# A transformer block with two expert layers: clears between the scatters, float32 up-projections from memory, and clamps and reciprocals on ScalarE

### Which function is being tuned?

```python
# attention (linear, 16 heads of 8)
qkv = x @ Wqkv.T + bqkv                    # rmsnorm and rotary embedding on q and k, then relu
vk  = einsum('bhlp,bhld->bhpd', [v,1], kf)
res = einsum('bhpd,bhld->bhlp', vk, qf); attn = res[..., :-1] / (res[..., -1:] + 1e-6)
x = x + rmsnorm(attn @ Wout.T + bout) * gout

# experts: 8 experts, each token goes to the best 2
scores = x @ Wr.T + br;  idx = top_k(scores + biases, 2);  val = softmax weights of the two, normalised
h = x @ Wl1[e] + bl1[e]                    # 128 -> 512
y = (silu(h[:256]) * h[256:]) @ Wl2[e] + bl2[e]
x = x + sum(val * y)

# mixing: a recurrence over the tokens, per channel
q = max(pp, u + k); y = (e^(pp-q) aa + e^(u+k-q) v) / (e^(pp-q) bb + e^(u+k-q))
q2 = max(pp + w, k); aa, bb, pp = e^(pp+w-q2) aa + e^(k-q2) v, e^(pp+w-q2) bb + e^(k-q2), q2
x = x + (sigmoid(xr @ Wr.T) * y) @ Wo.T

x = attention(layernorm(x)); x = experts(layernorm(x)); x = mixing(layernorm(x)); x = experts(layernorm(x))
```

### What was edited?

It does five things. Every scatter is followed by a clear of 64 float32 per partition on GpSimd (`space`), each to a place of its own; GpSimd waits for the last of such a series once, ahead of the first clear of the next series. The waits of `pace` are gone. The expert stages multiply in float32: four matmuls per tile instead of twelve, no split of tokens or weights, and ScalarE issues a DMA for each tile's up weights (256 KB) from memory into one of four buffers. The loop runs two tiles further ahead, in rounds of 12 tiles instead of 8, with 6 slots for tiles and results instead of 8 and three buffers for the gated values. In the mixing stage two clamps go from VectorE to ScalarE (as Relu), the reciprocal of the denominator becomes an inverse square root and a square on ScalarE, the layernorm's square root and reciprocal become one inverse square root on ScalarE, and VectorE computes the exponents before it takes the moments of the row.

```diff
-STEP = 8
+STEP = 12
+SLOTS = 6
+WSLOTS = 4
+GSLOTS = 3
+SPACER = 64
...
-            def pace(m, pair):
...
+            def space(at, count):
+
+                if at == 0:
+                    pool.wait_ge(spaced, 1)
+                    pool.sem_clear(spaced)
+                clear = nc.gpsimd.memset(spacer[:, at, :], 0.0)
+                if at == count - 1:
+                    clear.then_inc(spaced, 1)
...
                             nc.gpsimd.indirect_dma_start(
                                 queue_dram, bass.IndirectOffsetOnAxis(ap=place_i[s][:, at:at + 1], axis=0),
                                 hffn[s][c][:, j, :], None).then_inc(queued[s][c], 16)
+                            space(at, BT * TOPK)
...
                             nc.gpsimd.indirect_dma_start(
-                                result_dram, bass.IndirectOffsetOnAxis(ap=result_row[i][:, h:h + 1], axis=0),
-                                ytile[i][:, h, :], None, bounds_check=NO_RESULT - 1, oob_is_err=False).then_inc(y_stored[i], 16)
+                                result_dram, bass.IndirectOffsetOnAxis(ap=result_row[i % SLOTS][:, h:h + 1], axis=0),
+                                ytile[i % SLOTS][:, h, :], None, bounds_check=NO_RESULT - 1, oob_is_err=False).then_inc(y_stored[i % SLOTS], 16)
+                            space(i * XPARTS + h, STEP * XPARTS)
...
# ScalarE, experts
-                def weights(t, i, e):
-
-                    nc.scalar.activation(tile_up[i % 2][:, 0, :], up_hi[:, bass.ds(e * (2 * HID), 2 * HID)].bitcast(F32), ACT.Copy).then_inc(whi_ready, 1)
+                def weights(i, e):
+
+                    nc.scalar.dma_start(tile_up[i % WSLOTS][:], w_up[:, bass.ds(e * (2 * HID), 2 * HID)]).then_inc(tile_up_in[i % WSLOTS], 16)
...
# TensorE, experts
                     for h in range(2 * HCH):
-                        cols = slice(h * P, (h + 1) * P)
-                        hi, lo = (tile_up[at][:, part, cols] for part in range(2))
-                        nc.tensor.matmul(ps_up[at][:, h, :], hi, xt_parts[at][:, 0, :], start=True, stop=False)
-                        nc.tensor.matmul(ps_up[at][:, h, :], hi, xt_parts[at][:, 1, :], start=False, stop=False)
-                        last = nc.tensor.matmul(ps_up[at][:, h, :], lo, xt_parts[at][:, 0, :], start=False, stop=True)
+                        last = nc.tensor.matmul(ps_up[i % 2][:, h, :], tile_up[i % WSLOTS][:, h * P:(h + 1) * P], xt[i % 2][:],
+                                                start=True, stop=True)
...
+                def steps(n, left):
+
+                    e = read(mybir.EngineType.PE, tile_expert[0:1, bass.ds(n * STEP, STEP)], NE - 1)
+                    for i in range(STEP):
+                        if i + 2 < left:
+                            up(n, i + 2)
+                        if i + 4 < left:
+                            turn_x(n, i + 4)
+                        down(n, i, e[i])
...
# VectorE, plan: the low part of the weights
-                if f == FIRST:
-                    dve.wait_ge(hi_ready, 1)
-                else:
-                    dve.wait_ge(experts_in, 16 * (len(EXPERTS) + 1))
-                nc.vector.tensor_tensor(up_lo[:], up_raw, up_hi[:].bitcast(F32), ALU.subtract).then_inc(lo_ready, 1)
...
# ScalarE, mixing
                 act.wait_ge(past_expo, m)
-                nc.scalar.activation(expo[:, 2:4, :], expo[:, 2:4, :], ACT.Exp).then_inc(past_ex, 1)
+                nc.scalar.activation(expo[:, 2, :], gap_past, ACT.Relu, scale=-1.0)
+                nc.scalar.activation(expo[:, 3, :], gap_past, ACT.Relu).then_inc(clamped, 1)
+                act.wait_ge(clamped, 2 * m - 1)
+                nc.scalar.activation(expo[:, 2:4, :], expo[:, 2:4, :], ACT.Exp, scale=-1.0).then_inc(past_ex, 1)
...
+            def invert(row):
+
+                act.wait_ge(den_ready, row)
+                for c in range(HALVES):
+                    part = y_den[:, c * CHUNK:(c + 1) * CHUNK]
+                    nc.scalar.activation(part, part, ACT.Abs_reciprocal_sqrt).then_inc(root_ready, 1)
+                for c in range(HALVES):
+                    part = y_den[:, c * CHUNK:(c + 1) * CHUNK]
+                    act.wait_ge(root_ready, row * HALVES + (c + 1 - HALVES))
+                    nc.scalar.activation(part, part, ACT.Square).then_inc(inverted, 1)
...
                 if weighed:
                     weight(m - (BATCH - 2))
+                invert(m - BATCH)
...
# VectorE, mixing
-                settle(nc.vector.scalar_tensor_tensor(gap_past, top[:, before], w_sb[:, 0:1], ps_k, ALU.add, ALU.subtract))
-                nc.vector.tensor_scalar(expo[:, 2, :], gap_past, 0.0, None, ALU.min)
-                nc.vector.tensor_scalar(expo[:, 3, :], gap_past, -1.0, 0.0, ALU.mult, ALU.min).then_inc(past_expo, 1)
+                nc.vector.scalar_tensor_tensor(gap_past, top[:, before], w_sb[:, 0:1], ps_k, ALU.add, ALU.subtract).then_inc(past_expo, 1)
...
-                settle(nc.vector.scalar_tensor_tensor(y_den, e_r, 1.0, y_den, ALU.add, ALU.mult))
+                nc.vector.scalar_tensor_tensor(y_den, e_r, 1.0, y_den, ALU.add, ALU.mult).then_inc(den_ready, 1)
+
+            def divided(row):
+
                 for c in both:
                     part = slice(c * CHUNK, (c + 1) * CHUNK)
-                    settle(nc.vector.reciprocal(y_den[:, part], y_den[:, part]))
+                    dve.wait_ge(inverted, row * HALVES + (c + 1 - HALVES))
                     nc.vector.tensor_tensor(rwkv[:, part], y_num[:, part], y_den[:, part], ALU.mult).then_inc(rwkv_ready[c], 1)
...
                 if ahead:
                     scanned = maxima(m - (BATCH - 1))
+                divided(m - BATCH)
+                if ahead:
+                    exponents(m - (BATCH - 1), scanned)
                 for c in both:
                     dve.wait_ge(xres_ready[c], m)
                 moments(xres, stats2, moment2, var2_ready)
                 scales_for_experts(m)
-                if ahead:
-                    exponents(m - (BATCH - 1), scanned)
                 if two_ahead:
                     way_in_moments(m + 2)
```

More of the change, by code:

```diff
@@ L124, in program @@
         hmix = halves("hmix", [P, TPC, D])
-        xtiles = sb("xtiles", [P, STEP * XPARTS, ROW_W])
-        hffn = [halves("hffn", [P, TPC, ROW_W]), [xtiles[:, c * TPC:(c + 1) * TPC, :] for c in range(HALVES)]]
+        hffn = [halves(f"hffn{s}_", [P, TPC, ROW_W]) for s in range(2)]
         stats = halves("stats", [P, TPC, 6])
@@ L144, in program @@
             rotated = [rotated0, rotated1]
-        tile_up = [sb(f"tile_up{i}", [P, 2, 2 * HID], F32R) for i in range(2)]
+        tile_up = [sb(f"tile_up{i}", [P, 2 * HID]) for i in range(WSLOTS)]
         rope2 = sb("rope2", [P, TPC, 2 * D])
@@ L205, in program @@
         tile_expert = sb("tile_expert", [1, LOADED], I32)
-        xtile = [xtiles[:, i * XPARTS:(i + 1) * XPARTS, :] for i in range(STEP)]
-        result_row = [sb(f"result_row{i}", [P, XPARTS], I32) for i in range(STEP)]
-        ytile = [sb(f"ytile{i}", [P, XPARTS, D]) for i in range(STEP)]
+        xtile = [sb(f"xtile{i}", [P, XPARTS, ROW_W]) for i in range(SLOTS)]
+        result_row = [sb(f"result_row{i}", [P, XPARTS], I32) for i in range(SLOTS)]
+        ytile = [sb(f"ytile{i}", [P, XPARTS, D]) for i in range(SLOTS)]
         back_x = [qkv[c][:].rearrange("p j n -> p (j n)")[:, 0:TPC * TOPK * D].rearrange("p (m d) -> p m d", d=D) for c in range(HALVES)]
@@ L231, in program @@
         pair2 = lambda name, shape, dt: [sb(f"{name}{i}", shape, dt) for i in range(2)]
-        xt_parts = pair2("xt_parts", [P, 2, XROWS], F32R)
-        gated = pair2("gated", [P, HCH, XROWS], F32)
+        xt = pair2("xt", [P, XROWS], F32)
+        gated = [sb(f"gated{i}", [P, HCH, XROWS]) for i in range(GSLOTS)]
         tile_bias = [sb(f"tile_bias{i}", [P, 2 * HCH]) for i in range(STEP)]
[L237 to L240, removed]
+        expo = sb("expo", [P, 4, SEQ])
         final_x = ([a.rearrange("p (j d) -> p j d", d=D) for t in (rope_c, rope_s) for a in
@@ L321, in program @@
         FIRST, SECOND = 0, 1
-        N_TURN, N_WEIGHTS, N_UP, N_GATE, N_BACK = (XTILES + ahead for ahead in (3, 2, 1, 1, 0))
         PLACE_STEPS = 3
@@ L339, in read, with done, loaded, stored_before @@
                 skip_runtime_bounds_check_because="the table's entries are clamped where they are made")[1]
[L341 to L349, removed]
+        LAST = ROUNDS - 1
+        GATED_FIRST, YTILE_FIRST = 1, 2
+        def done(f, t):
+            return t + (1 + f * XTILES)
+        def loaded(f, n, slots, at):
+            return n * (16 * (STEP // slots)) + 16 * (f * (XTILES // slots) + at // slots + 1)
+        def stored_before(f, n, at):
+            return n * (16 * XPARTS * (STEP // SLOTS)) + 16 * (XPARTS * (f * (XTILES // SLOTS) + at // SLOTS) + 1)
         FIRST_USED = [(k_sb[:], consts), (wqkv_sb[:], w_qkv)]
@@ L400, in load, with reload @@
```

(150 more changed lines are left out.)

117 lines of the change are left out of this document (45 added, 72 removed).

### Where does the old version spend its time?

The page is one execution under the profiler, slowest core; times in us unless marked ns, Lnnn a source line. Parts: engine busy times, 40 slices in busy tenths (PEclk is TensorE's granted clock), DMA queues, the critical chain, the costliest instruction groups (busy, mean ns, idle before and its releaser), DMA issues.

```text
span 1355.5 us, 21163 instructions
## 1 busy us (share of the span) xinstructions
PE 861.5 (64%) x5110; PEld 704.8 (52%) x5111; DVE 915.6 (68%) x2976; ACT 660.6 (49%) x1788; POOL 629.2 (46%) x597
## 2 busy tenths in 40 slices
PE   3787877743087887778276666566432778786740
PEld 1565666643076877777133334333222767776740
DVE  5688877834465656555199999999953666555557
ACT  3676655622054444444566666565421444444435
POOL 3015444434545555555215555765434555555540
PEclk9778767865599889888577787776755998989985
DMA  7022222212232222222222222210183222222239
GB/s 221 16 59 79 78 74 74 65 57 63 71 82 69 75 67 73 72 60 58 78 62 68 83 84 91 76 64 22 39 239 79 76 70 73 70 71 69 64 95 312
DMA packets 144880, 111.79 MB, mean 82 GB/s; under 512 B 15779, under 2 KB 135724, under 8 KB 144464
## 3 DMA queue, kind: packets, MB, share of 16 engines
q1 hardware_dynamic: 126928, 77.58, 20.6%
q0 software_dynamic: 17920, 33.88, 7.9%
HBM read 62.84 MB, written 50.64 MB: 84 GB/s over the span
## 4 chain that ended last, share of the span: by engine, by line
PE 33%; DVE 30%; issue 13%; ACT 7%; POOL 5%; DMA 4%; another core or an unknown queue 4%; DVEq 2%; ACTq 1%; SPq 0%; POOLq 0%
PE banks L965 8%; PE banks L946 5%; PE banks L948 4%; POOL queue_dram L508 4%; PE banks L947 4%; DVE rope_c L1414 3%; PE banks L828 2%; PE banks L854 2%; DVE stats L1095 2%; PE banks L955 2%; PE banks L882 2%; DMA out<-xmid 1%; ACT gated L690 1%; PE banks L842 1%
## 5 line engine op out<-in xcount | busy, mean ns | idle before, releaser
L519 POOL DMA_INDIRECT result_dram<-ytile,result_row x288 | 285.1, 990 | 274.6 <-DVE ytile L1259 198.9
L508 POOL DMA_INDIRECT queue_dram<-hffn,place_i x192 | 223.8, 1166 | 203.9 <-DVE place_i L1177 119.4
L946 PE MATMUL banks<-xt_parts,tile_up 128*128 128x256 f32 x584 | 184.8, 316 | 90.9 <-DVE tile_up L1253 86.4
L1239 DVE SCALAR_TENSOR_TENSOR gated<-banks,tile_bias,gated 128x256 f32<-128x256 f32 x292 | 127.8, 479 | 102.7 <-ACT gated L690 80.9
L965 PE MATMUL banks<-wdown_sb,gated 128*128 x1152 | 167.9, 293 | 23.0 <-DVE gated L1239 22.7
L946 PEld LDWEIGHTS banks<-xt_parts,tile_up 128*128 128x128 f32 x584 | 118.8, 203 | 104.8 <-DVE xt_parts L1248 68.1
L947 PE MATMUL banks<-xt_parts,tile_up 128*128 128x256 f32 x584 | 172.2, 295 | 0.0
L948 PE MATMUL banks<-xt_parts,tile_up 128*128 128x256 f32 x584 | 172.0, 295 | 0.0
L690 ACT ACTIVATE gated<-banks,tile_bias 128x256 f32<-128x256 f32 x292 | 122.1, 471 | 100.6 <-PE banks L948 74.0
L965 PEld LDWEIGHTS banks<-wdown_sb,gated 128*128 128x128 f32 x1152 | 154.9, 208 | 26.6 <-issue 26.6
L696 ACT ACTIVATE xt_parts<-banks 128x256 fp32r<-128x256 f32 x150 | 58.0, 387 | 215.5 <-PE banks L955 177.3
(11 more groups left out here) (210 smaller groups left out, 2015.4 us busy)
## 6 DMA issues: line engine op xcount, KB each, us to landing
xtiles<-queue_dram SPq DMA_DIRECT2D x160, 130.0 KB
qkv<-result_dram SPq DMA_DIRECT2D x24, 512.0 KB, 4.3
x_dram<-xres SPq DMA_DIRECT2D x32, 256.0 KB
result_dram<-ytile,result_row POOLq DMA_INDIRECT x288
xin<-x SPq DMA_DIRECT2D x16, 256.0 KB
xold<-x SPq DMA_DIRECT2D x16, 256.0 KB
expo<-w_up SPq DMA_DIRECT2D x2, 2048.0 KB, 9.7
xin<-x_dram SPq DMA_DIRECT2D x16, 256.0 KB
```

The costliest lines, as they stand in the source:

```text
L508: nc.gpsimd.indirect_dma_start(queue_dram, bass.IndirectOffsetOnAxis(ap=place_i[s][:, at:at + 1], axis=0), hffn[s][c][:, j, :], None).then ...
L519: nc.gpsimd.indirect_dma_start(result_dram, bass.IndirectOffsetOnAxis(ap=result_row[i][:, h:h + 1], axis=0), ytile[i][:, h, :], None, boun ...
L946: nc.tensor.matmul(ps_up[at][:, h, :], hi, xt_parts[at][:, 0, :], start=True, stop=False)
L1239: last = nc.vector.scalar_tensor_tensor(gated[at][:, h, :], ps_up[at][:, HCH + h, :], tile_bias[(i + 1) % STEP][:, HCH + h:HCH + h + 1], g ...
```

### What were the times without the change?

| | before |
|---|---|
| time, median of 3 | 1347.24 us |
| profiled execution, its own time | 1357.32 us |
| its span | 1355.5 us, 21163 instructions |
| PE busy | 861.5 us, 64% |
| VectorE busy | 915.6 us, 68% |
| ScalarE busy | 660.6 us, 49% |
| GpSimd busy | 629.2 us, 46% |
| attention stage, about | 0 to 340 us |
| first expert stage, with its start, about | 340 to 650 us |
| mixing stage, about | 650 to 1000 us |
| second expert stage, with its start, about | 1000 to 1300 us |

### Faster or slower?

Slower: a run takes 4.0% more time than it did.

The kernel after takes 1403.0 us (median of 10 runs, 1395.75 to 1415.97), the kernel before 1350.37 us in the same comparison: a ratio of 1.0396, 95% interval 1.0354 to 1.0437. It is slower.

A forecast was written before the change was run, and what follows sets the result against it. Expert stages were held bound by a chain of weight copies and down matmuls, mixing by a loop through GpSimd. 1347 - 58 - 12 + 4 + 5 = 1286 us, lowered to 1282 for TensorE; range 1228 to 1322.

The forecast's parts named there:

- The attention rows I take as unchanged: Attention stage: the rows were taken to need the same time after the change; no saving or loss entered the sum.
- The way to the other side: Clears at 0.55 us or more: GpSimd sets 3.7 us a tile, mixing rows 8 us more, about 1395 us; slower: chance 0.05.
- TensorE was to run without holes, at 3.25 us a tile: Expert stages: without weight copies and looking two tiles ahead, 144 tiles at 3.25 us instead of 3.65 save about 58 us.
- the estimated 1.7 to 2.1: Expert stages: time in us for a tile's up matmuls as eight records of 256 columns, instead of twelve matmuls in 1.50.
- the estimated 3.1 to 3.5: Expert stages: us a tile on TensorE, from up matmuls, down matmuls, the turn and reading the expert table.
- The prediction's chain of copied weights and down matmuls: Expert stages before: up weights copied by VectorE and ScalarE hold TensorE; down matmuls hold VectorE; 3.65 us a tile.
- ten microseconds off VectorE would not come out: Mixing stage: VectorE loses two reciprocals and two clamps, some 10 of 40 us a row, with little expected in the time.
- the rows would be nearly equal: Mixing stage: 8 rows taken at plus 0.5 us each, 4 us in the sum.
- The loop through GpSimd: Mixing stage: scatters, four sums, next row's moments and placing take about 38.5 us a row without any removed work.
- The 12 us for the low part of the weights and the second load: Ahead of the stages: the weights' low part and the second 2 MB load fall away, saving about 12 us.

### Why was the prediction wrong?

The main cause of the loss is that the change took away `pace`, the waits between GpSimd's pairs of scatters in the attention stage. Without them GpSimd issues 16 indirect DMAs back to back, and while it does, TensorE's semaphores change up to 15 us after the matmuls that raise them; ScalarE, VectorE and then TensorE itself stand still. Taking `pace` out of the kernel before, with nothing else changed, made it 1400.35 us against 1349.66 us; putting it back into the kernel after made that 1351.08 us. The eight attention rows went from 249.9 to 294.9 us. With GpSimd waiting instead only for the landing of each of its own pairs, they took 246.0 us, and no semaphore was over 1 us late within its scatters; that kernel still took 1402.69 us, because its longer series left 42 us more of scatters behind the last row.

- **"The attention rows I take as unchanged" is the step that failed.** The prediction gave no reason for it and so priced the loss of the waits at nothing. It was 45 us of the profiled 50. The kernel before showed it too: while its sixth row, which is not paced, was scattered, ScalarE waited 8.53 us for "remote" in front of the same instruction for which it waits 59.5 us in all in the kernel after. The prediction did not use that line:

```profile
284.31 0.28 ACT L626 ACTIVATE out_squares<-banks 128x128 f32<-128x128 f32 x1 [8.53 <-remote]
```

- **The way to the other side came near the measured time by luck.** It was to be 1395 us, from clears of 0.55 us or more. A clear lengthens a series by 0.01 to 0.03 us, and without any clear the kernel took 1404.73 us. Nor do its terms give 1395: 3.7 us for each of 144 tiles instead of 3.65, 8 us more for each of 8 mixing rows and the 12 us saved ahead of the stages come to about 1406 us.
- **In the expert stages TensorE was to run without holes, at 3.25 us a tile; 3.54 to 3.58 us came out.** Both stages gained 19 us, not 58. The up matmuls took 1.73 us, within the estimated 1.7 to 2.1, and a tile that nothing held took 2.84 us on TensorE, less than the estimated 3.1 to 3.5. The rest went in holes: 12 times in 150 us of the first stage TensorE stood still for some 2 us, waiting for what ScalarE and VectorE make from its own results, and after six scatters in a row the semaphore of the up matmuls had changed up to 5 us late. The kernel before had such delays too: in 27 of 60 tiles of its first stage the Silu began over 1 us after the up matmuls, in 38 of 60 in the kernel after. The prediction's chain of copied weights and down matmuls left them out. When `pace` was put back and GpSimd also waited for the up matmuls of a later tile, a tile took 3.30 to 3.32 us, and the kernel 32 us less than with `pace` alone. So the moments at which GpSimd scatters did cost this time. But the Silu still began over 1 us late in 33 of 60 tiles, against 40 with `pace` alone: how much of the gain comes from semaphores that are less late stays open.
- **In the mixing stage it was right that ten microseconds off VectorE would not come out, and wrong that the rows would be nearly equal.** The loop through GpSimd was to take 38.5 us a row; the terms given for it (25.1, 5, 1.5 and 8.3) add up to 39.9, so it was nearer to the row's 40 us than was said. A row then cost 3 us more, not 0.5. With `pace` put back and, besides it, all of the moved work and its old order, the kernel took 1327.38 us against 1351.08 us with `pace` alone, so this part of the change costs about 24 us. By the trace of one row, the reciprocals had covered a wait: before, VectorE ran them from 779.0 to 786.4 us while TensorE made the keys of the next row from 778.8 to 784.0, and the first half was divided 3.4 us after the denominators. After, VectorE is idle for 6.17 us until the keys are there, because the maximum scan stands ahead of the division in its order, and both halves are divided only at 826.1, 8.4 us after the denominators were done at 817.7. The order alone did not do it: ScalarE weighed expert results until 822.4 and had the inverses only at 824.7. The second half's sum then met a late semaphore: its matmuls ended at 830.65, and ScalarE took it at 833.41. In this row the matmuls of the sums, which came after TensorE had stood idle for 3.02 us, also ran at a granted clock of 0.50 (1.2 GHz), in 3.78 us; before, with TensorE at work from 778.8 on, it was 1.00 (2.4 GHz), and they took 2.2 us; over the whole stage the granted clock was 0.73 in both kernels. No run tells these parts apart.
- **The starts of the stages gave nothing.** The 12 us for the low part of the weights and the second load did not show: from the eighth placing of a stage to its first result it was 41.4 us before and 41.8 us after in the first expert stage, 41.2 and 41.3 us in the second.

With `pace` put back, the parts of the change nearly cancel: by the profiled executions of the kernel before and of that one, the attention rows became 11.5 us and the two expert stages 15.5 us shorter, and the mixing rows 23.4 us longer.

What stays open is how GpSimd's scatters hold TensorE's semaphores, and which of them. Not every one is held: in the mixing stage of the kernel before, with the same unbroken series, 5 of 36 were over 1 us late, at most 1.86 us.

### What carries over to other kernels?

A wait on an engine with time to spare can be what keeps another engine's results moving: here the removal of GpSimd's waits cost 50 us. Before such a wait is taken out, its effect on the others must be measured; a stretch of the same kernel that lacks it, here the sixth row, can show it. When a profile gives "remote" or an unknown queue as the releaser of a wait on TensorE, set the time of the semaphore's change beside the end of the matmul, and look at what GpSimd was issuing. Work that is moved off a busy engine gains only what it did not hide: here two reciprocals lay over another engine's projection.

### What was not expected of the hardware?

TensorE's semaphores came late by up to 15.3 us during series of indirect DMAs of GpSimd, 27 of 44 by more than 1 us in the attention stage of the kernel after, and none of 101 outside such a series; with GpSimd waiting for each pair's landing it was none of 62. The matmuls behind them had gone on in the meantime, and the held semaphores then changed in a burst, three within 0.12 us. The Trainium skill ("PSUM — Partial Sum Buffer", "Engine vs sequencer instructions") says that updates attached to an engine's instruction fire when the instruction completes. The ends of matmuls are modelled in these profiles, but the next ones had started, and one semaphore still changed 10.8 us later; here the measurement decides. Whether the update fired late or arrived late, the record does not tell.

A scatter of GpSimd that took 0.96 us as a rule took 2.64 us beside VectorE's scan and 4.28 us within a run of five VectorE operations on 1024 elements (811.8 to 817.7). Not every scatter beside such work was slow:

```profile
806.54 2.64 POOL L507 DMA_INDIRECT queue_dram<-hffn,place_i  x1 [10.60 <-remote]
...
811.72 0.97 POOL L507 DMA_INDIRECT queue_dram<-hffn,place_i  x1 [0.16 <-issue]
...
813.01 4.28 POOL L507 DMA_INDIRECT queue_dram<-hffn,place_i  x1 [0.16 <-issue]
...
817.62 0.96 POOL L507 DMA_INDIRECT queue_dram<-hffn,place_i  x1 [0.16 <-issue]
...
826.64 1.01 POOL L507 DMA_INDIRECT queue_dram<-hffn,place_i  x1 [0.16 <-issue]
```

The Trainium skill ("SBUF — State Buffer", "SBUF: two separate sides") says that VectorE, when its operation has two inputs in SBUF and GpSimd's reads SBUF, or when it runs in a two-port mode, and GpSimd share a pair of ports, and that the one that starts first holds it for the whole instruction. The trace agrees in part: the slow scatters began after a two-input operation of VectorE (806.03, 812.97), and the quick one of 811.72 before one (811.84); but that of 826.64 began after one (826.14) and took 1.01 us. That the port is the cause is not shown.
